# Aggregating before the linear layer in a fused graph and mixture-of-experts kernel, with one joint power on GpSimd

**Trace summary.** One profiled execution on the slowest core, in us unless ns is written; L12 is line 12 of the kernel. 1 busy time (PEld: TensorE's weight loads), 2 busy tenths in 40 slices (PEclk: granted clock), 3 DMA queues, 4 the chain that ended last, 5 costly groups with the idle time before them and its releaser, 6 DMA issues.

```text
span 554.8 us, 15108 instructions
## 1 busy us (share of the span) xinstructions
PE 503.3 (91%) x3489; PEld 408.9 (74%) x3490; DVE 431.2 (78%) x1935; ACT 361.5 (65%) x819; POOL 364.0 (66%) x417
## 2 busy tenths in 40 slices
PE   1689999999999999999970799999999999999992
PEld 1567777767776777777640599999999999999992
DVE  5689999979998989999733577777777777777762
ACT  1578988978987888988850455555555555555550
POOL 3235888878887888888774065546666666665664
PEclk9999999999999999999995699999999999999997
DMA  4952233233233333211113333322322222233110
GB/s 124 293 140 84 84 109 118 75 104 106 80 108 88 99 107 118 78 35 37 44 45 95 79 89 81 84 72 77 88 79 81 78 82 75 80 83 85 42 39 16
DMA packets 68944, 48.28 MB, mean 87 GB/s; under 512 B 8964, under 2 KB 64521, under 8 KB 68882
## 3 DMA queue, kind: packets, MB, share of 16 engines
q1 hardware_dynamic: 57920, 29.17, 20.2%
q0 software_dynamic: 8448, 17.52, 9.3%
q10 hardware_dynamic: 2514, 0.92, 0.7%
HBM read 29.42 MB, written 18.66 MB: 87 GB/s over the span
## 4 chain that ended last, share of the span: by engine, by line
PE 65%; POOL 17%; issue 9%; DVE 5%; DMA 2%; ACT 1%; DVEq 0%; ACTq 0%; SPq 0%; POOLq 0%
POOL table L427 10%; PE ps_h L607 6%; PE ps_h L608 6%; PE ps_h L609 6%; PE ps_f L617 5%; PE ps_g L617 5%; PE ps_a L617 5%; PE ps_u L617 5%; PE ps_f L499 4%; POOL pow_out L410 3%; PE ps_x L598 3%; PE ps_u L509 3%; PE ps_g L539 3%; PE ps_h L527 3%; PE ps_h L528 3%
## 5 line engine op out<-in xcount | busy, mean ns | idle before, releaser
L455 POOL DMA_INDIRECT out_dram<-result,token x136 | 135.3, 995 | 78.8 <-DVE result L1068 50.4
L760 ACT ACTIVATE hidden<-ps_h,b_col 128x512 f32<-128x512 f32 x136 | 93.3, 686 | 91.7 <-PE ps_h L609 91.5
L427 POOL DMA_INDIRECT table<-rows,index x128 | 128.7, 1006 | 35.6 <-issue 35.3
L710 ACT ACTIVATE hidden<-ps_h,b_col 128x512 f32<-128x512 f32 x128 | 89.6, 701 | 8.1 <-PE ps_h L529 8.1
L410 POOL TENSOR_TENSOR pow_out<-pow_in,minus_half 128x8 f32<-128x8 f32 x32 | 53.5, 1672 | 39.3 <-DVE pow_in L901 38.9
L607 PE MATMUL ps_h<-yhat_hi,w_hi 128*128 128x512 f32 x136 | 65.5, 482 | 1.7 <-DVE yhat_lo L1030 1.5
L527 PE MATMUL ps_h<-x2hat_hi,w_hi 128*128 128x512 f32 x128 | 58.5, 457 | 4.7 <-issue 2.7
L608 PE MATMUL ps_h<-yhat_lo,w_hi 128*128 128x512 f32 x136 | 54.5, 401 | 0.0
L609 PE MATMUL ps_h<-yhat_hi,w_lo 128*128 128x512 f32 x136 | 54.3, 400 | 0.0
L687 ACT ACTIVATE feats<-ps_f,dinv 128x128 f32<-128x128 f32 x128 | 36.5, 368 | 23.5 <-PE ps_f L499 23.5
L528 PE MATMUL ps_h<-x2hat_lo,w_hi 128*128 128x512 f32 x128 | 50.7, 396 | 0.0
(11 more groups left out here) (138 smaller groups left out, 1237.4 us busy)
## 6 DMA issues: line engine op xcount, KB each, us to landing
rows_b<-table SPq DMA_DIRECT2D x132, 69.5 KB
x_in<-in_x_dram SPq DMA_DIRECT2D x32, 256.0 KB, 3.1
adj_in<-in_adj_dram SPq DMA_DIRECT2D x32, 256.0 KB, 3.7
out_dram<-result,token POOLq DMA_INDIRECT x136, 2.4
wd_sb<-in_L_ffn_Wd_dram SPq DMA_DIRECT2D x4, 512.0 KB, 8.4
table<-rows,index POOLq DMA_INDIRECT x128, 2.6
bd_all<-in_L_ffn_bd_dram SPq DMA_DIRECT2D x1, 512.0 KB, 7.0
table<-filler SPq DMA_DIRECT2D x5, 69.5 KB, 3.7
```

The costliest lines, as they stand in the source:

```text
L427: pool.indirect_dma_start(table, bass.IndirectOffsetOnAxis(ap=index[:, g.slot, t:t + 1], axis=0), rows[:, g.slot, t], None).then_inc(scatt ...
L455: pool.indirect_dma_start(out_rows, bass.IndirectOffsetOnAxis(ap=token[:, q.slot, t:t + 1], axis=0), result[:, q.slot, t], None, bounds_ch ...
L710: act.activation(hidden[:, 0, c], ps_h[c % 2][:], ACT.Gelu, bias=b1_col[:, c:c + 1]).then_inc(h_sb, 1)
L760: act.activation(hidden[:, q.slot2, c], ps_h[c % 2][:], ACT.Gelu, bias=b1_col[:, c:c + 1]).then_inc(bh_sb, 1)
```

**Timings so far.**

| what | value |
|---|---|
| median of 3 runs | 557.47 us (556.15 to 557.6) |
| profiled execution, span | 554.8 us |
| TensorE (PE) busy | 503.3 us, 91% |
| VectorE (DVE) busy | 431.2 us, 78% |
| ScalarE (ACT) busy | 361.5 us, 65% |
| GpSimd (POOL) busy | 364.0 us, 66% |
| stretch 90 to 240 us (phase A) | PE 147.75, DVE 136.32, ACT 129.30, POOL 124.09 us busy |
| granted TensorE clock in that stretch | 1.00 |

**Computes.**

```python
# x: (128, 128, 128), adj: (128, 128, 128); W: (128, 128), b: (128,)
def gnn(h, adj, W, b):
    degree = adj.sum(-1)
    d = where(isinf(degree ** -0.5), 0, degree ** -0.5)
    norm_adj = adj * d[:, :, None] * d[:, None, :]
    return relu(norm_adj @ (h @ W.T + b))

def moe(h):                      # 16384 tokens
    H = gelu(h @ W1 + b1)        # 128 -> 512
    probs = softmax(H @ Wg + bg) # 8 experts
    e = argmax(probs)
    return probs[e] * (H @ Wd[e] + bd[e])

x = x + gnn(layernorm(x), adj, W, b)
x = x + moe(layernorm(x))
```

**Change tried.** With d for the vector of dinv, the graph layer goes from diag(d) A diag(d) (xhat W^T + b) to diag(d) A (diag(d) xhat) W'^T. The factor diag(d) of the source side is put into xhat itself, and 1 is added to the normalized value before: xhat becomes d (x_norm + 1). Since a normalized row sums to zero, adding one constant to each row of W gives the bias: W' = W - (rowsum(W) - b) / D, whose rows sum to b. The product with the adjacency comes first and gives the transposed layout that the product with W' needs, so that xhat is not transposed. The bias matmul and its three bfloat16 parts go. On GpSimd the power of eight columns (first norm, degree) and that of four columns (second norm) are joined into one of twelve, and an addition of zero copies four columns of the result into rows. The diff, cut to its core:

```diff
-            def powers1(g):
-
-                pool.wait_ge(stat, g.n + 1)
-                after(pool, xhat_act, g.n)
-                after(pool, xhat_ok, g.n)
-                pool.tensor_tensor(pow_out[:], pow_in[:, T:3 * T], minus_half[:], ALU.pow).then_inc(pow1, 1)
-
-            def powers2(g):
-
-                pool.wait_ge(stat, g.n + 3)
-                pool.tensor_tensor(rows[:, g.slot, :, C_RSTD], pow_in[:, 0:T], minus_half[:, 0:T], ALU.pow
-                                   ).then_inc(pow2, 1)
+            def powers(nxt, one):
+
+                if nxt:
+                    pool.wait_ge(stat, nxt.n + 1)
+                    after(pool, xhat_act, nxt.n)
+                    after(pool, xhat_ok, nxt.n)
+                else:
+                    pool.wait_ge(stat, one.n + 3)
+                cols = slice(0 if one else T, 3 * T if nxt else T)
+                pool.tensor_tensor(pow_out[:, cols], pow_in[:, cols], minus_half[:, cols], ALU.pow).then_inc(pow1, 1)
+                if one:
+                    pool.wait_ge(pow1, one.n + 3)
+                    pool.tensor_tensor(rows[:, one.slot, :, C_RSTD], pow_out[:, 0:T], zero[:], ALU.add).then_inc(pow2, 1)
...
+                if group(k, c + 1) or group(k, c - 1):
+                    powers(group(k, c + 1), group(k, c - 1))
...
-            pe.wait_ge(gnn_in, 16 * 2)
-            pe.transpose(ps_f[:, 0:P], gnn_w_sb[:], ident[:]).then_inc(wt_ps, 1)
-            pe.wait_ge(wt_sb, 1)
-
-            def xhat_transposes(g):
+
+            def adj_transposes(g):
+                pe.wait_ge(a_load[g.slot], 16 * (g.nth + 1))
+                after(pe, at_sb, g.n)
+                for t in range(T):
+                    last = pe.transpose(ps_a[:, t * P:(t + 1) * P], adj_in[:, g.slot, t], ident[:])
+                last.then_inc(at_ps, 1)
+
+            def fold_transpose():
+                pe.wait_ge(fold_step, 3)
+                pe.transpose(ps_r[:, 0:P], gnn_w_fold[:], ident[:]).then_inc(wt_ps, 1)
+
+            def mix(g):
+
                 pe.wait_ge(xhat_ok, g.n + 1)
                 pe.wait_ge(xhat_act, g.n + 1)
-                after(pe, at_sb, g.n)
-                for t in range(T):
-                    last = pe.transpose(ps_a[:, t * P:(t + 1) * P], xhat[:, t], ident[:])
-                last.then_inc(xt_ps, 1)
-
-            def adj_transposes(g):
-                pe.wait_ge(a_load[g.slot], 16 * (g.nth + 1))
-                pe.wait_ge(xt_sb, g.n + 1)
-                for t in range(T):
-                    last = pe.transpose(ps_a[:, t * P:(t + 1) * P], adj_in[:, g.slot, t], ident[:])
-                last.then_inc(at_ps, 1)
-
-            def features(g):
-
-                pe.wait_ge(xt_sb, g.n + 1)
+                pe.wait_ge(at_sb, g.n + 1)
+                after(pe, m_sb, g.n)
+                for t in range(T):
+                    last = pe.matmul(ps_f[:, t * P:(t + 1) * P], xhat[:, t], adj_t[:, t], start=True, stop=True)
+                last.then_inc(m_ps, 1)
+
+            def linear(g):
+                pe.wait_ge(m_sb, g.n + 1)
                 if g.fixed and g.n == 0:
-                    pe.wait_ge(gnn_b_in, 16 * 3)
-                after(pe, f_sb, g.n)
-                pe.matmul(ps_f[:], ones[0:3, :], gnn_b3[:], start=True, stop=False, skip_group_check=True)
-                for t in range(T):
-                    last = pe.matmul(ps_f[:, t * D:(t + 1) * D], xhat_t[:, t * P:(t + 1) * P], gnn_wt[:],
-                                     start=False, stop=(t == T - 1), skip_group_check=True)
-                last.then_inc(f_ps, 1)
-
-            def aggregate(g):
-
-                pe.wait_ge(f_sb, g.n + 1)
-                pe.wait_ge(at_sb, g.n + 1)
+                    pe.wait_ge(wt_sb, 1)
                 after(pe, agg_ok, g.n)
                 for t in range(T):
-                    last = pe.matmul(ps_u[:, t * D:(t + 1) * D], adj_t[:, t], feats[:, t], start=True, stop=True)
+                    last = pe.matmul(ps_u[:, t * D:(t + 1) * D], mixed_t[:, t * P:(t + 1) * P], gnn_wt[:],
+                                     start=True, stop=True)
                 last.then_inc(u_ps, 1)
...
-                nxt, cur, two, three = (group(k, c + d) for d in (1, 0, -2, -3))
+                cur, two, three = (group(k, c + d) for d in (0, -2, -3))
                 if two:
                     x2_transposes(two)
                 if cur:
                     adj_transposes(cur)
+                if isinstance(k, int) and c == 0:
+                    fold_transpose()
                 if three:
                     gate(three)
                 if cur:
-                    features(cur)
-                if two and not cur:
-                    hidden_chunk(two, 0)
+                    mix(cur)
                 if three:
                     logits(three)
-                if two and cur:
+                if two:
                     hidden_chunk(two, 0)
-                if two:
                     hidden_chunk(two, 1)
                 if cur:
-                    aggregate(cur)
+                    linear(cur)
                 if two:
                     hidden_chunk(two, 2)
+                    hidden_chunk(two, 3)
                 if three:
                     ranks(three)
-                if nxt:
-                    xhat_transposes(nxt)
-                if two:
-                    hidden_chunk(two, 3)
...
             def normalize1(g):
 
                 act.wait_ge(shift1_ok, g.n + 1)
-                after(act, xt_ps, g.n)
+                after(act, m_ps, g.n)
                 for t in range(DVE_TILES, T):
                     last = act.activation(xhat[:, t], x_in[:, g.slot, t], ACT.Identity, bias=shift1[:, t:t + 1],
-                                          scale=pow_out[:, t:t + 1])
+                                          scale=scale1[:, t:t + 1])
                 last.then_inc(xhat_act, 1)
-
-            def xhat_copy(g):
-                act.wait_ge(xt_ps, g.n + 1)
-                after(act, f_ps, g.n)
-                act.copy(xhat_t[:], ps_a[:]).then_inc(xt_sb, 1)
 
             def adj_copy(g):
                 act.wait_ge(at_ps, g.n + 1)
+                after(act, m_ps, g.n)
+                act.copy(adj_t[:].rearrange("p t m -> p (t m)"), ps_a[:]).then_inc(at_sb, 1)
+
+            def mixed_copy(g):
+                act.wait_ge(m_ps, g.n + 1)
                 after(act, u_ps, g.n)
-                act.copy(adj_t[:].rearrange("p t m -> p (t m)"), ps_a[:]).then_inc(at_sb, 1)
-
-            def feats_copy(g):
-
-                act.wait_ge(f_ps, g.n + 1)
-                act.wait_ge(dinv_ok, g.n + 1)
-                after(act, u_ps, g.n)
-                for t in range(T):
-                    last = act.activation(feats[:, t], ps_f[:, t * D:(t + 1) * D], ACT.Copy,
-                                          scale=dinv[:, g.slot2, t:t + 1])
-                last.then_inc(f_sb, 1)
+                act.copy(mixed_t[:], ps_f[:]).then_inc(m_sb, 1)
+
+            def fold_copy():
+                act.wait_ge(wt_ps, 1)
+                act.copy(gnn_wt[:], ps_r[:, 0:P]).then_inc(wt_sb, 1)
...
-            dve.wait_ge(wt_ps, 1)
-            dve.tensor_copy(gnn_wt[:], ps_f[:, 0:P]).then_inc(wt_sb, 1)
-
-            def split_gnn_b():
+            def fold_gnn_b():
 
                 dve.wait_ge(gnn_in, 16 * 2)
-                rest = [gnn_b_row[:], gnn_b_rest[:, 0], gnn_b_rest[:, 1]]
-                for part in range(3):
-                    if part:
-                        dve.wait_ge(gnn_b_step, 2 * part)
-                    dve.tensor_copy(gnn_b_part[:, part], rest[part].rearrange("a (t f) -> a t f", t=1).to_broadcast(
-                        [1, T, D])).then_inc(gnn_b_step, 1)
-                    if part < 2:
-                        dve.wait_ge(gnn_b_step, 2 * part + 1)
-                        dve.tensor_tensor(rest[part + 1], rest[part], gnn_b_part[:, part, 0], ALU.subtract
-                                          ).then_inc(gnn_b_step, 1)
+                dve.tensor_reduce(gnn_w_sum[:], gnn_w_sb[:], AX_X, ALU.add).then_inc(fold_step, 1)
+                dve.wait_ge(fold_step, 1)
+                dve.tensor_scalar(gnn_w_shift[:], gnn_w_sum[:], gnn_b_col[:, 0:1], -1.0 / D,
+                                  ALU.subtract, ALU.mult).then_inc(fold_step, 1)
+                dve.wait_ge(fold_step, 2)
+                dve.tensor_scalar(gnn_w_fold[:], gnn_w_sb[:], gnn_w_shift[:, 0:1], None, ALU.add).then_inc(fold_step, 1)
...
-                        last = dve.tensor_scalar(xhat[:, t], x_in[:, nxt.slot, t], mean1[:, t:t + 1],
-                                                 pow_out[:, t:t + 1], ALU.subtract, ALU.mult)
+                        last = dve.tensor_scalar(xhat[:, t], x_in[:, nxt.slot, t], scale1[:, t:t + 1],
+                                                 shift1[:, t:t + 1], ALU.mult, ALU.add)
                         if t == DVE_TILES - 1:
                             last.then_inc(xhat_ok, 1)
 
@@ -937,26 +907,33 @@
```

(97 more changed lines are left out.)

**Forecast.** The prediction took a VectorE-GpSimd loop around the twelve-column power as the bound: 8.12 + 0.08 + 0.2 = 8.4 us a group, 32 groups adding 9 us, setup and drain returning some 4; 562 us, range 551 to 569.

**After the run.** The kernel now needs 1.3% more time.

The changed kernel took 564.57 us (median of 4 runs, 563.41 to 565.07) against 557.54 us (556.15 to 557.83) for the kernel before: a ratio of 1.0126, with a 95% interval of 1.0104 to 1.0148. It is 1.3% slower. The profiled executions have spans of 562.7 and 554.8 us, 7.9 us apart.

What follows compares the result with a forecast made beforehand.

Steps and rivals of the forecast that it cites:

- the joint power: GpSimd, graph-layer stretch: twelve-column power ends at about 155.99, dinv starts near 156.06; VectorE's wait changes owner, stays as long.
- GpSimd's own work: GpSimd, each group: work claimed to stay as long, 2.35 us plus an addition against 2.68 us.
- TensorE's saving: TensorE, each group: 0.49 us of xhat transposes and 0.32 us of bias matmul go, 0.81 us; not expected to show.
- a loop between VectorE and GpSimd: VectorE and GpSimd, graph-layer stretch: their mutual waits take over from TensorE, 8.4 us a group.
- the power's price: GpSimd: eight columns take 1.68 us, four 1.00 us, so 0.17 us a column and 2.35 us for twelve.
- two more operations on VectorE: VectorE, behind dinv: ms1 and scale1 with their waits, at most 0.16 us each, taken as 0.2 us, partly overlapped.
- the group before: Kernel before, graph-layer stretch: groups follow each other in 8.12 us, 158.47 less 150.35 on TensorE.
- the steady loss: Graph-layer groups: 8.4 us each after the change instead of 8.12, so 32 groups add 9 us.
- what is given back: Setup without the bias split and its three small loads, and drain with less TensorE work: some 4 us returned.

**Why the prediction was right, and where it missed.**

The kernel was to take 562 us, in a range from 551 to 569, slower rather than faster; it took 564.57 us against 557.54. The direction and the range held, and so did the main step, that the joint power and not TensorE sets the pace after. One step failed, that GpSimd's own work stays as long, and several sizes were off; that the time came out only 2.6 us from the forecast is partly luck, as errors of opposite sign met.

**Main cause.** The kernel got slower because the two powers on GpSimd were joined. With the powers taken apart again and all else of the change kept, it took 548.88 us, 0.981 of the kernel before; with the powers joined alone, in the kernel before, it took 567.40 us, 1.015 of it. The join costs by making GpSimd's sequence longer, since GpSimd has hardly a free moment in this phase: it waits 1.8 us of 150 ahead of its powers, and in the kernel before it waited 1.6 us besides the 4.8 that stood behind two long waits of VectorE. From one power to the next a group took 8.10 us before and 8.58 after (groups with four scatters, long waits left out), and the difference has two parts. First, from the power to the first scatter GpSimd needs 3.17 us for 3.00. Second, the third scatter takes 1.39 us on average for 1.07, because it starts inside an addition of VectorE. The first part is GpSimd's own; a kernel with the powers apart and an addition of zero behind them shows that its sequence sets the pace, for VectorE gets its eight columns 1.71 us after the start of the power, GpSimd never waited for pow_in between 90 and 240 us, and the kernel still took 564.36 us. The second part comes through VectorE: it can't go on before all twelve columns are done, 2.30 us for 1.67, so that its addition starts 5.68 us after the power in place of 5.03 with the powers apart, just ahead of the third scatter. These parts are read from the traces, and no run isolated them. The 0.83 us for which VectorE stands in each group are not their sum: in the kernel with the addition of zero it stood for 16.8 us of 150 behind powers of eight columns, and in the changed kernel for 15.0 behind powers of twelve. In 12 of 26 groups of the changed kernel GpSimd goes from the last scatter straight to the next power (within 0.05 us), and its sequence alone sets the length; in most of the others it waits for pow_in, up to 0.3 us, so that VectorE's wait for the power counts there directly; by how much stays open.

**Right: TensorE's saving is not seen.** The prediction held that the 0.81 us a group taken from TensorE would not come through, since a loop between VectorE and GpSimd takes over. With the powers apart, a group takes 8.06 us, and the kernel before without its two unexplained waits on VectorE takes 8.05. Nothing of the 0.81 us shows even there, which fits a GpSimd that had next to no slack in the kernel before. Whether TensorE was spared all of the 0.81 us stays open: its busy time over the 29 groups fell from 7.99 to 7.60 us a group with the powers apart.

**Right: the power's price.** Four columns took 1.00 us and eight 1.68, so twelve were put at 2.35; they took 2.30. dinv, which VectorE forms from the power, then starts 2.33 us after the power's start, where the prediction's times give 2.42.

**Mis-sized: two more operations on VectorE.** The two small operations that the new graph layer adds there (ms1 and scale1) were put at 0.2 us a group. In a kernel without them, and so without the source side's degree factor and the bias, the group fell from 8.58 to 8.47 us: 0.1.

**Missed: GpSimd's own work.** The prediction said that GpSimd's work stays as long, 2.35 us and an addition against 2.68. It counted busy times, not the steps between them. The addition waits for the power (0.07 us), takes 0.20, and the gap of issue ahead of the first scatter is 0.39 to 0.46 us where it was 0.17. And the later place of VectorE's row addition makes one scatter of each group take 1.31 to 1.46 us in place of 0.96. These together brought GpSimd to 8.45 us in many groups, past the 8.4 us forecast for the loop.

**Mis-sized: the group before.** The length of a group in the kernel before was read off one pair of TensorE rows as 8.12 us. Over 29 groups it is 8.19 us as it stands, and 8.05 without two waits of VectorE, 3.95 us together, that wait for nothing the profile shows. After the change it is 8.58. So the steady loss was 0.53 us a group, 15.3 us, not 9.

**Mis-sized: what is given back.** Setup and drain were put at some 4 us together and gave 3.3 and 0.5. Not foreseen was that the changed kernel is rid of the two unexplained waits of VectorE, 3.95 us. This made good for part of what the loop cost more, which is why the sum came out only 2.6 us from the measured time.

**What to carry to other kernels.**

Joining two small operations saves a fixed cost once (here some 0.35 us) and makes the first consumer wait for the whole: look at who needs which columns first. An engine that is busy for 82% of a stretch (GpSimd here, 123.14 of 150 us) can have no slack at all, if the fixed gaps between its instructions fill the rest; add up its sequence from start to start, gaps included, for one period before you call it free. A wait for such an engine is no measure of what its last instruction costs: VectorE waited 16.8 us of 150 for powers of eight columns in a kernel whose GpSimd had more to do, and 15.0 us for powers of twelve. And where TensorE leads the chain by little, taking work from it buys nothing; here the next limit stood at the same 8.05 us.

**What the runs showed of the hardware.**

- The power on GpSimd costs by the column: 1.00 us for 4 columns of 128 partitions, 1.67 for 8, 2.30 for 12, or about 0.16 us a column and 0.35 fixed.
- A row scatter issued from GpSimd takes 0.96 us in most places (1.03 as the first of a group) and up to 1.51 us when it starts together with a 0.67 us addition of VectorE that has both inputs in SBUF. As the start of the scatter moves through the addition, its excess follows what is left of it (0.54 us after 0.01 us, 0.37 us after 0.18 us, 0.25 us after 0.29 us, none after 0.64 us). When the scatter starts first, neither is longer: in the kernel with the powers apart the addition starts 0.61 to 0.62 us into the second scatter, and they take 0.67 or 0.68 and 0.95 or 0.96 us. The order settles into a pattern that repeats: in the kernel with powers apart and an addition, groups come in runs of 8.35 and of 9.1 us.
- In the kernel before, in the one with the powers joined and in the one with two operations less, VectorE stood twice for 1.8 to 2.2 us with no releaser, about 50 us (six groups, one round of the loop) apart, always at the first instruction of a group; in the changed kernel and in the two that have its graph layer and the powers apart it didn't. The page's row of one instruction queue goes with it:

```profile
q14 instruction: 41, 0.34, 0.2%
```

```profile
q14 instruction: 30, 0.25, 0.2%
```

The first is the kernel before, the second the changed one. In the six kernels it was 40 or 41 packets where there were waits and 30 where there were none. The times of the packets fit too. From 110 to 210 us the three kernels with waits have 9 or 10 packets of this queue and the three others none. And at each of the six waits one packet starts, from 0.2 us before the wait's start to 0.2 us after it. The loop of this phase has three rounds and so jumps back twice. That instructions were fetched again at the jump back fits all of this, but no run here isolated it: it stays an inference, and why a few instructions more or less bring it about stays open.
